# Order of an instruction's waits, and the score tiles of a half step without maxima, in a fused attention kernel

### Which function is being tuned?

```python
def reference(queries, keys, values, Wq_w, Wq_b, Wk_w, Wk_b, Wv_w, Wv_b, ffn_weights, ffn_scale, ffn_bias):
    # queries (16, 1024, 256); keys, values (1, 1024, 256); NH = 16, DH = 16
    xn = layernorm(queries, eps=1e-5)
    q = relu(xn @ Wq_w.T + Wq_b)
    k = relu(keys @ Wk_w.T + Wk_b)
    v = relu(values @ Wv_w.T + Wv_b)
    qh, kh, vh = split_heads(q), split_heads(k), split_heads(v)
    score = einsum('bhsd,bhtd->bhst', qh, kh) / sqrt(DH)
    attn = softmax(score, axis=-1)
    a = einsum('bhst,bhtd->bhsd', attn, vh)
    a = transpose(a, (0, 1, 3, 2)).reshape(q.shape) + xn
    w = (ffn_weights >= 0) * 2 - 1
    y = clip(einsum('bsi,oi->bso', xn, w) * ffn_scale + ffn_bias, -100, 100)
    return queries + a + y
```

### What was edited?

Where an instruction has two waits or more, their order is changed: in `turn_maxima`, in the three kinds of `do_job`, in `take_difference` and in `take_rows`. `plan` is told whether the half step has maxima (`now`), and where it has none it counts no tile for differences. Only `half_step(NB, 0, False, ...)` has scores and `now` false. VectorE's own call of `plan` is unchanged.

```diff
--- before.py
+++ after.py
@@ -265,13 +265,13 @@
 
         DIFFS, REDS = differences(TILES - 1), reductions(TILES - 1)
 
-        def plan(hh, some, rows_duo):
+        def plan(hh, some, rows_duo, now=True):
 
             duos, tile, bank = [], hh * (UNITS + DIFFS + len(JOBS[0])), 0
             for d in range(DUOS):
                 at = {}
                 for what in ("first", "job", "second", "difference"):
-                    there = {"job": some and d in JOB_DUOS[hh], "difference": is_difference(LEAD + 4 * d + 2)}
+                    there = {"job": some and d in JOB_DUOS[hh], "difference": now and is_difference(LEAD + 4 * d + 2)}
                     if there.get(what, True):
                         at[what] = tile % 2
                         tile += 1
@@ -538,8 +538,8 @@
                           start=True, stop=True).then_inc(s_mm, 1)
 
             def turn_maxima(b, hh, to):
+                pe.wait_ge(s_ms, b * 2 + hh + 1)
                 ps = bank(b, to, s_mrow, 2, hh + 1)
-                pe.wait_ge(s_ms, b * 2 + hh + 1)
                 rows = ps[0:MROWS * HALF, :].bitcast(BF16)
                 for st in range(NST):
                     mm = pe.transpose(rows[:, st * P:(st + 1) * P], mparts[:, st, :, :, :], identb[:, :])
@@ -549,16 +549,16 @@
 
                 nb = b + hh
                 if kind == "turn":
+                    pe.wait_ge(s_xn, nb * NA + k + 1)
                     ps = tile(b, to, s_xTc, NA, k + 1, hh)
-                    pe.wait_ge(s_xn, nb * NA + k + 1)
                     for ic in range(IC):
                         for j in range(J):
                             mm = pe.transpose(ps[:, ic * BANK + j * P:ic * BANK + (j + 1) * P],
                                               xn[:, k, j, ic * P:(ic + 1) * P], ident[:, :])
                     mm.then_inc(s_xT, 1)
                 elif kind == "project":
+                    pe.wait_ge(s_xs, nb * NA + k + 1)
                     ps = tile(b, to, s_qr, 4, oc * 2 + k + 1, hh)
-                    pe.wait_ge(s_xs, nb * NA + k + 1)
                     cols = slice(oc * P, (oc + 1) * P)
                     for ic in range(IC):
                         pe.matmul(ps[:, 0:BANK], wq_high[:, ic, cols], xnT_high[:, k, ic, :],
@@ -570,8 +570,8 @@
                     mm.then_inc(s_q, 1)
                 else:
 
+                    pe.wait_ge(s_xs, nb * NA + k // 2 + 1)
                     ps = tile(b, to, s_dense, 4, k + 1, hh)
-                    pe.wait_ge(s_xs, nb * NA + k // 2 + 1)
                     for j in range(2):
                         dst = ps[:, j * H:(j + 1) * H]
                         rows = slice((k % 2 * 2 + j) * P, (k % 2 * 2 + j + 1) * P)
@@ -624,7 +624,7 @@
                         for n, (s, per, k, shift) in held.items():
                             held[n] = (s, per, k, shift - 1)
                 some = ahead or (now and hh == 0)
-                for d, at in enumerate(plan(hh, some, ROWS_DUO)):
+                for d, at in enumerate(plan(hh, some, ROWS_DUO, now)):
                     job, n = duo_job(hh, some, d)
                     if att:
                         scores(b, hh, att, 2 * d, at["first"])
@@ -673,14 +673,14 @@
                 while not is_difference(before):
                     before -= 1
                 made = reductions(before + 1) if before >= 0 else reductions(before + 1 + TILES) - REDS
+                wait(act, s_mx, b * 2 * REDS + hh * REDS + made)
                 act.wait_ge(s_mm, b * 2 * TILES + hh * TILES + n + 1)
-                wait(act, s_mx, b * 2 * REDS + hh * REDS + made)
                 nc.scalar.activation(excess[:, :], score_ps[src][:, 0:BANK], ACT.Relu).then_inc(s_relu, 1)
 
             def take_rows(b, hh, ahead, src):
-                act.wait_ge(s_mT, b * 2 + hh + 1)
                 wait(act, s_split, b * 4 + (6 if ahead else 4))
                 wait(act, s_rows[1 - hh], (b + hh) * 32)
+                act.wait_ge(s_mT, b * 2 + hh + 1)
                 nc.scalar.activation(mrows[:, :], ring[src][0:MROWS * HALF, :].bitcast(BF16),
                                      ACT.Copy).then_inc(s_mrow, 1)
 
```

### Where does the old version spend its time?

How to read it: one execution, slowest core, us unless ns; L and a number is a source line. 1 busy time by engine, 2 the same in 40 slices (tenths; PEclk the granted TensorE clock), 3 DMA queues, 4 the chain that set the end, 5 groups by cost and what they waited for, 6 DMA issues and landing times.

```text
span 3071.4 us, 60964 instructions
## 1 busy us (share of the span) xinstructions
PE 2891.7 (94%) x17860; PEld 1171.8 (38%) x17860; DVE 2417.3 (79%) x4558; ACT 2458.6 (80%) x2857; POOL 993.3 (32%) x1007
## 2 busy tenths in 40 slices
PE   5999999999999999999999999999999999999985
PEld 3443333343333433333343333334333333434321
DVE  4878888888888887888888788888878888888830
ACT  1158888888888888888888888888888888888785
POOL 5232414334241433323134332323433233343001
PEclk7579999999999999999999999999999999999998
DMA  7001121121111212112121111212111111211111
GB/s 122 24 32 52 44 65 51 61 64 49 44 57 59 56 60 60 32 58 64 54 58 63 54 38 58 62 54 62 63 50 39 61 57 59 60 59 37 40 51 36
DMA packets 73941, 166.63 MB, mean 54 GB/s; under 512 B 27491, under 2 KB 28518, under 8 KB 71622
## 3 DMA queue, kind: packets, MB, share of 16 engines
q1 hardware_dynamic: 73670, 163.00, 18.3%
HBM read 36.71 MB, written 17.83 MB: 18 GB/s over the span
## 4 chain that ended last, share of the span: by engine, by line
PE 47%; issue 22%; ACT 21%; DVE 6%; POOL 2%; ACTq 1%; DMA 1%; DVEq 0%; SPq 0%; POOLq 0%
PE value_ps L515 16%; PE ring L537 13%; ACT probs L659 12%; PE score_ps L501 11%; ACT excess L678 8%; DVE mx L774 5%; PE score_ps L579 2%; PE score_ps L564 1%; PE score_ps L556 1%; PE score_ps L581 1%; PE score_ps L566 1%; PE score_ps L568 1%; DVE stats L799 1%; POOL fin L881 1%; PE ring L545 1%
## 5 line engine op out<-in xcount | busy, mean ns | idle before, releaser
L774 DVE TENSOR_REDUCE mx<-ring 128x1 f32<-128x512 f32 x3136 | 2017.1, 684 | 431.6 <-PE ring L537 273.0
L659 ACT ACTIVATE probs<-score_ps 128x1024 f32<-128x1024 f32 x2048 | 1997.3, 1022 | 260.0 <-PE score_ps L501 250.6
L537 PE MATMUL ring<-kstack,qstack 48*128 48x512 f32 x3616 | 1120.1, 457 | 20.4 <-DVE mx L774 8.7
L515 PE MATMUL value_ps<-probs,vones 128*32 128x512 f32 x8192 | 1094.2, 606 | 1.2 <-ACT probs L659 0.8
L501 PE MATMUL score_ps<-qstack,kstack 51*128 51x512 f32 x4096 | 871.4, 447 | 90.6 <-ACT excess L678 61.8
L537 PEld LDWEIGHTS ring<-kstack,qstack 48*128 48x128 f32 x3616 | 509.8, 189 | 937.1 <-DVE mx L774 835.7
L501 PEld LDWEIGHTS score_ps<-qstack,kstack 51*128 51x128 f32 x4096 | 395.6, 185 | 464.4 <-ACT probs L659 222.3
L881 POOL TENSOR_TENSOR dense<-dense,affine 128x512 f32<-128x512 f32 x128 | 164.0, 1281 | 921.8 <-ACT dense L712 920.5
L770 DVE CUSTOM_DVE_ANT_0 excess<-ring,excess 128x512 f32<-128x512 f32 x480 | 331.7, 691 | 90.5 <-ACT excess L678 78.0
L678 ACT ACTIVATE excess<-score_ps 128x512 f32<-128x512 f32 x480 | 286.9, 598 | 136.5 <-PE score_ps L537 78.2
L515 PEld LDWEIGHTS value_ps<-probs,vones 128*32 128x32 f32 x8192 | 161.5, 108 | 341.1 <-issue 299.8
(11 more groups left out here) (75 smaller groups left out, 1337.8 us busy)
## 6 DMA issues: line engine op xcount, KB each, us to landing
qstack<-parts SPq DMA_DIRECT2D x768, 64.0 KB, 2.5
fin<-taken SPq DMA_DIRECT2D x256, 128.0 KB, 2.9
xin<-x SPq DMA_DIRECT2D x16, 1024.0 KB, 7.8
base_cur<-base_new SPq DMA_DIRECT2D x16, 1024.0 KB, 5.4
fin<-recip SPq DMA_DIRECT2D x32, 512.0 KB
out<-fin SPq DMA_DIRECT2D x32, 512.0 KB, 2.6
qstack<-proj SPq DMA_DIRECT2D x64, 48.0 KB
kstack<-base_cur SPq DMA_DIRECT2D x8, 256.0 KB, 12.1
```

The lines of the kernel that those rows point to most:

```text
L515: mm = pe.matmul(value_ps[h4 * 32:(h4 + 1) * 32, :], vones[:, 2 * tp + c, hh * HALF + side * PAIRS + 2 * g + j, :, :], probs[:, q % 2 * GR ...
L537: pe.matmul(ps, qstack[nh][rows, pair, st * P:(st + 1) * P], keys, start=True, stop=True).then_inc(s_mm, 1)
L659: nc.scalar.activation(probs[:, q % 2 * GROUP + u % GROUP, :], score_ps[src][:, :], ACT.Exp, scale=EXP_SCALE).then_inc(s_probs, 1)
L774: nc.vector.tensor_reduce(most, src[:, :], AX.X, ALU.max).then_inc(s_mx, 1)
```

### What were the times without the change?

| | before |
|---|---|
| median of 3 runs | 3078.78 us (3077.95 to 3078.82) |
| profiled execution, its own time | 3073.21 us |
| span of the profile | 3071.4 us |
| granted TensorE clock, mean | 0.971 of full speed |
| PE busy | 2891.7 us, 94% |
| ACT busy | 2458.6 us, 80% |
| DVE busy | 2417.3 us, 79% |
| POOL busy | 993.3 us, 32% |
| exponentials, L659 | 2048 of 1022 ns |
| Relu of the differences, L678 | 480 of 598 ns |
| maxima matmuls, L537 | 3616 to the ring, 480 to a score tile |
| ACT idle in the stretch 2945 to 3044 us, before exponentials | 12.0 us in 21 places |

### What happened to the run time?

| | before | after |
|---|---|---|
| median | 3078.36 us (4 runs, 3071.92 to 3078.82) | 3033.97 us (4 runs, 3033.15 to 3036.80) |
| span of the profile | 3071.4 us | 3035.0 us |
| copies of the maxima rows, 2nd to 30th (28 half steps) | 2530.0 us | 2490.7 us |
| the same, one pair of half steps (one batch) | 180.7 us | 177.9 us |
| the same, 30th to the end of the span | 295.1 us | 291.7 us |

The account below looks back on a forecast made before the run. ScalarE's exponentials were taken to pace the last half step, and maxima, scores and VectorE to share the pace in the others. Sum: 3078.8 - 5.7 (tiles) - 3.6 (wait order) = 3069.5 us, range 3061.5 to 3075.5.

Parts of the forecast that it names:

- the count: Half steps with differences: late Relu's 0.1 us winnable only where ScalarE idled before it, 95 of 480 times, 9.5 us at most.
- the discount: Of the wait order's 9.5 us at most, only 3 to 4 us counted, as maxima, scores and VectorE share the pace.
- I count nothing: Changed wait order in TensorE's jobs (160 or so) and the rows' copy (32): no gain counted.
- The last half step: Scores without maxima: alternating tiles give back perhaps 0.35 us, at most 0.41, at each of fifteen places: 5.3 to 6.1 us.
- the one even duo that already alternated: Last half step: the even duo without a counted difference tile, idle 0.19 us there instead of 0.60.
- The way to a slower end: Loop: earlier Relus shift scores against maxima, adding some 0.3 us bank wait per half step, 9 us: 3082 us; slower 0.04.
- the order's term: Wait order in the other half steps, Relu at 0.65 us against an exponential's 0.55: 3.6 us in the sum.

### Why was the prediction right in direction and far too small?

**The main cause.** ScalarE's Relu of the difference had two waits: first for its matmul, which comes late, then for VectorE's reductions, met long before. In the loop the second wait's value is computed by a register instruction, and it was this instruction that held the late wait. So after the matmul's signal came the register instruction, 0.565 us after the matmul's start, and the Relu another 0.08 us later. With the two waits swapped, and nothing else, the Relu starts 0.57 us after its matmul instead of 0.65 and the kernel took 3044.82 instead of 3075.96 us (ratio 0.9904, 0.9887 to 0.9920); 28 half steps of the loop take 34.1 us less, 0.081 for each of 420 Relus. That is most of the 44.4 us.

**Where the cost lay.** Computing both values ahead of both waits, with the matmul's wait still named first in the source, gave 3043.57 us and the same start at 0.57; in that run's trace the reductions' wait stands on an instruction of its own 1.60 us ahead, and the matmul's on the Relu. A third wait, met long before, cost 32.6 us when it stood behind the matmul's wait (Relu at 0.72 us), and in the 28 half steps nothing when it stood ahead of it (2490.4 against 2490.7 us). So what was paid for is each instruction that comes between the matmul's signal and the Relu: the one that holds the late wait, and any behind it.

The Trainium skill's page "Perfetto Trace Analysis", under "Per-engine timelines", has an instruction of the sequencer alone hold the sequencer while it waits, and a ScalarE activation pushed into a wait queue, after which the sequencer goes on decoding. By that rule a Relu behind a waiting register instruction is not even decoded when the matmul is done. The starts at 0.57, 0.65 and 0.72 us with none, one and two register instructions in between fit it; the queue itself is seen in no trace here.

**The step that failed** was the count. The prediction saw that the Relu starts 0.65 us after its matmul and an exponential, behind one wait, 0.55 us after its scores, but said that these 0.1 us could be won only where ScalarE stood idle before the Relu, "95 times of 480", 9.5 us at most. The list of idle times leaves out gaps of up to 0.15 us. In a usual period before, two exponentials ended at 1504.32 us (1502.38 + 1.94) and the Relu began at 1504.39. That looks like work back to back, but four exponentials of 1.02 us take 3.77: one begins some 0.1 us before the recorded end of the one ahead. So ScalarE had been free for some 0.17 us (an estimate: 0.07 and 0.1), and the Relu was late. Of the 420 Relus in the loop 406 started 0.64 to 0.65 us after their matmul and none earlier, whatever ScalarE did before, and after the change all 420 started at 0.56 to 0.58. A start pinned to its releaser in nearly every instance is the sign that it waits for it; 95 should have been the 420 of the loop.

**The second failed step** was the discount, "I count 3 to 4 us" because maxima, scores and VectorE share the pace. Here they share it by following the Relu. TensorE runs in program order; the scores that need the tile the Relu frees stand behind it, then the weighting, then the maxima. In the period without a job each step moved with the Relu: scores 1.30 to 1.22, weighting 1.97 to 1.89, next difference matmul 5.09 to 5.02 us. The third wait behind the matmul's moved the same period to 5.16. Nothing in this cycle absorbed the 0.08 us. With 420 times 0.08 us the term is 34 us where 3.6 was written, and 34.1 were measured.

**"I count nothing" for TensorE's jobs and the rows' copy** was also low. With the Relu's line put back in the changed kernel the 28 half steps take 2523.5 instead of 2530.0 us; from the Relu's swap alone to the whole change they go from 2495.9 to 2490.7. So 5 to 7 us. In the 28 half steps TensorE's matmuls stood idle behind the Relu for 11.1 us before the dense jobs and 6.7 before the transposes with the tiles changed alone, and for 9.1 and 4.4 with the jobs' and the copy's order changed as well: 4.3 us that point to the jobs. Which of them brings how much was not tried.

**The last half step** was right in its mechanism and nearly in its size. For fifteen places where two score pairs in a row went to the same tile "5.3 to 6.1 us" was forecast, and from the first copy of weighted values to the last it is 6.2 to 6.3 us (69.3 to 63.1, and 63.0 with the alternating tiles alone); over all 64 exponentials of the half step, first start to last, it is 6.7 (70.6 to 63.9). The idle time left is 0.24 to 0.26 us rather than the 0.19 read from the one even duo that already alternated, which makes 0.35 a place. But between the first and the last copy fifteen such idle times became eleven: those next to a copy went altogether, which the forecast had not counted. The whole-run time of the tiles alone, 4.6 us less (1.5 to 7.7), agrees.

**The way to a slower end** did not come: no wait for a bank was added; the weight loads of the ring matmuls waited for VectorE's reductions 835.7 us before and 833.9 after. So the direction came from a true reading of both mechanisms and not from luck; the size of the order's term was off by nearly ten times. All told, the 39.3 us of the 28 half steps (both changes of order) and 6.3 of the last half step, less some 2 to 4 that the swap costs outside the loop (last section), make 42 to 44 us, and 42.5 (by the ratio) to 44.4 (by the medians) were measured.

### What carries over to other kernels?

Where one instruction has several waits, see to it that the wait met last is held by that instruction itself, and by nothing ahead of it. In a loop that computes each wait's value in turn, that meant to write it last. Where the values are constants, or all in registers first, it meant to write it first (last section). So look in the trace's records, or in the built program, which instruction holds which wait. A register instruction between the late signal and the work cost 0.07 to 0.08 us each time, and in this kernel all of it was paid. To see whether an instruction waits, take the time from its releaser's start to its own start over many instances: if it is the same each time, it waits, whether or not the list of idle times names it. Then follow one whole period from row to row before giving a small delay a discount.

### What did the runs show of the hardware beyond that?

Where all values are constants (the half steps outside the loop, written out one by one) the order in the source has the opposite effect, and a smaller one. There the Relu started 0.57 us after its matmul with the matmul's wait written first. Before, outside the loop, timeline:

```profile
2903.59 0.49 PE L537 MATMUL score_ps<-kdiff,qstack 48*128 48x512 f32 x1
...
2904.15 0.60 ACT L678 ACTIVATE excess<-score_ps 128x512 f32<-128x512 f32 x1
```

After, outside the loop:

```profile
2888.45 0.49 PE L537 MATMUL score_ps<-kdiff,qstack 48*128 48x512 f32 x1
...
2889.07 0.60 ACT L678 ACTIVATE excess<-score_ps 128x512 f32<-128x512 f32 x1
```

It is 0.62 to 0.63 us with the matmul's wait written last, and the period there is 5.07 instead of 5.01 us. The records of the traces show why. Two constant waits in a row need no register instruction; the one written first stays on the Relu, and the others go to a semaphore instruction of their own ahead of it. Medians of the times after the matmul's start:

| | the matmul's wait is held by | that one starts | the Relu starts |
|---|---|---|---|
| in the loop, before | a register instruction | 0.565 us | 0.645 us |
| in the loop, one more wait behind | the first of two register instructions | 0.564 us | 0.718 us |
| in the loop, order swapped, or both values ahead | the Relu | 0.566 us | 0.566 us |
| outside, the matmul's wait written first (five kernels) | the Relu | 0.57 us | 0.57 us |
| outside, the matmul's wait written last | a semaphore instruction | 0.566 us | 0.628 us |
| outside, the same with a third wait ahead | a semaphore instruction with two waits | 0.566 us | 0.649 us |

So it is the same rule inside and outside: what holds the late wait starts 0.56 to 0.57 us after the matmul, and where that is not the Relu the Relu comes 0.06 to 0.15 us later. With the matmul's wait written last, 59 of the 60 Relus outside the loop are of the slower kind; at 0.06 us each that is 3.7 us by estimate. From the 30th copy of the rows to the end the changed kernel takes 291.7 us and the same with the Relu's line put back 287.2, so it may be as much there, but the granted clock differs too (0.94 and 0.95). A kernel with one order in the loop and the other outside was not run.
